# Group flags through TensorE, a later scaling step, joined stores of the context keys and one skipped branch in a decoder layer

**Profiler page.** The page is one execution under the profiler, slowest core; times in us unless marked ns, Lnnn a source line. Parts: engine busy times, 40 slices in busy tenths (PEclk is TensorE's granted clock), DMA queues, the critical chain, the costliest instruction groups (busy, mean ns, idle before and its releaser), DMA issues.

```text
span 1333.5 us, 15435 instructions
## 1 busy us (share of the span) xinstructions
PE 1131.2 (85%) x4976; PEld 544.1 (41%) x5000; DVE 620.0 (46%) x1092; ACT 557.6 (42%) x1161; POOL 607.2 (46%) x495
## 2 busy tenths in 40 slices
PE   6388999999998799997998978998669998770997
PEld 3244444443443334443553424443334453340443
DVE  0157666664555655443455403563426464232354
ACT  0001777774756445443344544452225354310211
POOL 4000666656626375433468645443226374654122
PEclk9666999999998989998999988999779999675999
DMA  8552444342434311343242231213344220106232
GB/s 313 175 172 92 138 120 120 119 144 76 137 129 124 100 44 37 97 152 115 82 126 75 77 115 45 80 54 100 121 149 131 56 52 25 40 2 239 90 108 70
DMA packets 85668, 141.51 MB, mean 106 GB/s; under 512 B 12146, under 2 KB 28146, under 8 KB 85578
## 3 DMA queue, kind: packets, MB, share of 16 engines
q1 hardware_dynamic: 74828, 116.93, 29.1%
q0 software_dynamic: 4544, 14.77, 2.9%
q10 hardware_dynamic: 6208, 8.72, 1.9%
HBM read 89.43 MB, written 51.74 MB: 106 GB/s over the span
## 4 chain that ended last, share of the span: by engine, by line
PE 61%; DMA 12%; DVE 8%; POOL 6%; issue 5%; ACT 3%; SPq 3%; POOLq 0%; DVEq 0%; ACTq 0%
PE ps L1045 9%; PE ps L1004 9%; PE ps L1132 7%; PE ps L1100 7%; PE ps L1023 7%; PE ps L1265 5%; PE ps L1055 4%; POOL area L708 3%; DMA k_sc<-area 3%; DMA q_sc<-area 3%; DVE m_part L1291 2%; PE ps L1009 2%; DMA qst<-q_sc 2%; SPq L366 2%; PE ps L1027 1%
## 5 line engine op out<-in xcount | busy, mean ns | idle before, releaser
L708 POOL TENSOR_TENSOR area<-area 128x512 f32<-128x512 f32 x320 | 398.3, 1276 | 355.2 <-PE ps L1045 339.7
L847 ACT ACTIVATE area<-ps 128x512 f32<-128x512 f32 x640 | 346.2, 599 | 278.8 <-PE ps L1023 150.5
L1291 DVE TENSOR_REDUCE m_part<-ps 128x1 f32<-128x512 f32 x512 | 325.5, 683 | 118.9 <-PE ps L1004 117.8
L1004 PE MATMUL ps<-kst,qst 96*128 96x512 f32 x512 | 250.1, 494 | 50.2 <-DVE m_part L1291 34.8
L1023 PE MATMUL ps<-qst,kst 97*128 97x512 f32 x512 | 192.9, 419 | 19.7 <-ACT area L847 19.7
L1004 PEld LDWEIGHTS ps<-kst,qst 96*128 96x128 f32 x512 | 100.9, 198 | 195.4 <-DVE m_part L1291 109.3
L1045 PE MATMUL ps<-area,vall 128*32 128x512 f32 x1280 | 179.5, 634 | 0.3 <-DVE m_part L1293 0.3
L1023 PEld LDWEIGHTS ps<-qst,kst 97*128 97x128 f32 x512 | 99.5, 196 | 63.2 <-ACT area L847 36.8
L1293 DVE TENSOR_REDUCE m_part<-ps 128x2 f32<-128x512 f32 x128 | 85.7, 682 | 82.1 <-PE ps L1012 55.4
L1009 PE MATMUL ps<-kst,qst 96*128 96x256 f32 x256 | 77.6, 387 | 38.5 <-issue 14.2
L702 POOL TENSOR_TENSOR atta<-atta,dn 128x512 f32<-128x512 f32 x17 | 21.6, 1272 | 177.1 <-DVE dn L1377 177.1
(11 more groups left out here) (153 smaller groups left out, 1087.4 us busy)
## 6 DMA issues: line engine op xcount, KB each, us to landing
q_sc<-area SPq DMA_DIRECT2D x96, 256.0 KB
qst<-q_sc SPq DMA_DIRECT2D x32, 768.0 KB, 6.1
area<-mask_dram SPq DMA_DIRECT2D x64, 256.0 KB, 3.7
xs_sc<-pc POOLq DMA_DIRECT2D x8, 774.0 KB, 12.0
atta<-xs_sc SPq DMA_DIRECT2D x20, 258.0 KB, 2.7
xres<-x_dram SPq DMA_DIRECT2D x16, 256.0 KB, 4.5
x_sc<-xres SPq DMA_DIRECT2D x16, 256.0 KB, 2.2
xres<-x_sc SPq DMA_DIRECT2D x16, 256.0 KB, 3.0
```

Of the source, the lines that this page charges most:

```text
L708: nc.gpsimd.tensor_tensor(probs[slot(2 * q)][:, h, :], probs[slot(2 * q)][:, h, :], probs[1][:, h, :], ALU.add).then_inc(s["dadd"], 1)
L847: nc.scalar.activation(probs[slot(n)][:, h, :], ps[:, (4 * n + h) % 3, :], ACT.Exp, scale=SCALE).then_inc(s["exp"], 1)
L1004: last = mm(ps[:, bank, :], qst[0:R, u % 3, h, i * P:(i + 1) * P], kst[0:R, k * S + half * 512:k * S + half * 512 + 512], start=True, stop ...
L1291: nc.vector.reduce_max(m_part[:, n // 2, n % 2:n % 2 + 1], ps[:, bank, :], AX.X).then_inc(s["a_red"], 1)
```

**Timings so far.**

| | before |
|---|---|
| median of the runs | 1335.59 us |
| the profiled execution's own time | 1335.59 us |
| its span | 1333.5 us |
| PE busy | 1131.2 us (85%) |
| DVE, ACT, POOL busy | 620.0, 557.6, 607.2 us (46%, 42%, 46%) |
| chain that ended last | PE 61%, DMA 12%, DVE 8%, POOL 6%, issue 5% |
| score matmul L1023, 97x128 by 97x512 | 419 ns mean |
| granted clock of TensorE | 0.905 of full speed, mean |

**Reference program.**

```python
def reference(x, ctx, mask, ...):          # x (2, 1024, 512), ctx (2, 2048, 512), all f32
    # self attention: 16 query heads on 4 key heads of width 32, bias on q, k, v, o
    attn = softmax(einsum('bghnd,bhsd->bghns', q, k) * 32 ** -0.5)
    x = layernorm(x + out(attn @ v))
    # cross attention to ctx: 16 heads; keys where mask == 1 are masked out
    scores = einsum('bhqd,bhkd->bhqk', Q, K) / sqrt(32)
    scores = where(mask == 1, -1e9, scores)    # the mask leaves only the tail of the 2048 keys open
    x = layernorm(x + out(softmax(scores) @ V))
    # mixture of 8 experts, each token goes to its best one
    probs = softmax(x @ router_w + router_b)
    y = max(probs) * (x @ expert_w[argmax(probs)] + expert_b[argmax(probs)])
    return layernorm(x + y)
```

**Change tried.** Five things differ. The flags of the key groups were reduced over the partitions by POOL's `partition_all_reduce`; now a job `GR` multiplies them with a column of ones on PE, and DVE compares the sums with 0.5. `scaled` of a unit of self attention is issued on POOL behind the pair sums of the same step, not ahead of them. The first output products `WO` and their transposes `TR` are one step later. The context keys are laid out as (part, head and row, both batches), so that each part is stored by one DMA for both batches, and loaded by three DMAs rather than one. On PE one branch on the larger of both batches' flags stands around the two general branches.

```diff
-            put(4 * t + 5, 1 + i, 0, ("WO", t, i))
-            at[begin(4 * t + 5) + 5 + i, 0].append(("TR", t, i))
+            put(4 * t + 5, 2 + i, 0, ("WO", t, i))
+            at[begin(4 * t + 5) + 6 + i, 0].append(("TR", t, i))
...
+    put(8, 2, 0, ("GR", 0))
...
-        xk_sc = dram("xk_sc", (B * H * R, GK))
+        xk_sc = dram("xk_sc", (3 * D, B * GK))
...
                     else:
-                        for b in range(B):
-                            sp.dma_start(xk_sc[(b * H + 4 * a) * R:(b * H + 4 * a + 4) * R, :].rearrange("(h c d) t -> c h d t", c=3, d=DH)[c],
-                                         src[:, b * GK:(b + 1) * GK]).then_inc(done, 16)
+                        sp.dma_start(xk_sc[c * D + a * P:c * D + (a + 1) * P, :], src).then_inc(done, 16)
...
             def load_cross_keys(b, k):
-                sp.dma_start(kst32[0:R, k * S:(k + 1) * S].rearrange("r (h t) -> r h t", h=4),
-                             xk_sc[(b * H + 4 * k) * R:(b * H + 4 * k + 4) * R, :].rearrange("(h r) t -> r h t", r=R)).then_inc(s[f"k_ld{k}"], 16)
+                for c in range(3):
+                    sp.dma_start(kst32[c * DH:(c + 1) * DH, k * S:(k + 1) * S].rearrange("r (h t) -> r h t", h=4),
+                                 xk_sc[c * D + k * P:c * D + (k + 1) * P, b * GK:(b + 1) * GK].rearrange("(h d) t -> d h t", d=DH)).then_inc(s[f"k_ld{k}"], 16)
...
-                if n == 66:
-                    pool.wait_ge(s["grp_ok"], 1)
-                    nc.gpsimd.partition_all_reduce(grp_r[:, :, :].rearrange("p b g -> p (b g)"),
-                                                   grp_m[:, :, :].rearrange("p b g -> p (b g)"), P, RMAX).then_inc(s["grp_all"], 1)
...
-                if 1 <= u <= 15 and c == 7:
-                    scaled(u - 1)
                 for v in range(15, 31):
                     if n == begin(v + 2 if v < 30 else 32) + (1 if v < 30 else 1):
                         scaled(v)
                 if n % 2 and n < NSTEP:
                     for h in range(4):
                         pair_sum(n // 2, h)
+                if 1 <= u <= 15 and c == 7:
+                    scaled(u - 1)
...
+                elif kind == "GR":
+                    pe.wait_ge(s["grp_ok"], 1)
+                    last = mm(ps[0:1, bank, 0:B * (NG + 1)], ones[:, 0:1], grp_m[:, :, :].rearrange("p b g -> p (b g)"), start=True, stop=True)
...
             def general():
                 dense = dense_flags(pe)
-                for b in range(B):
-                    chain = s[f"dq{b}"]
-                    with pe.If(dense[b]):
+                with pe.If(pe.value_load(tbl[0:1, 4:5], min_val=0, max_val=1)):
+                    for b in range(B):
+                        chain = s[f"dq{b}"]
+                        with pe.If(dense[b]):
...
+                elif job[0] == "GR":
+                    dve.wait_ge(s["mi_mm"], JOB[job] + 1)
+                    nc.vector.tensor_scalar(grp_r[0:1, :, :].rearrange("p b g -> p (b g)"), ps[0:1, BANK_M, 0:B * (NG + 1)], 0.5, None, ALU.is_gt)\
+                      .then_inc(s["mi_free"], 1)
...
             def group_table(b):
                 g = grp_r[0:1, b, :]
-                dve.wait_ge(s["grp_all"], 1)
+                dve.wait_ge(s["mi_free"], JOB["GR", 0] + 1)
...
                     if n == 69:
+                        flag(nc.vector.tensor_tensor(tbl[:, 4:5], fl[:, 0, 2:3], fl[:, 1, 2:3], ALU.max))
                         dve.sem_inc(s["tbl_ok"], 1)
```

More of the change, by code:

```diff
@@ L136, in stored @@
 def stored(n):
-    return sum(96 if HEADS[i][0] == "CK" else 48 for i in range(n % 2, n + 1, 2)) if n >= 0 else 0
+    return 48 * len(range(n % 2, n + 1, 2)) if n >= 0 else 0
 def job_bank(m):
@@ L273, in decoder_layer @@
         fl = sb("fl", [1, 8, NG])
-        tbl = sb("tbl", [1, 4], I32)
+        tbl = sb("tbl", [1, 5], I32)
         two_ones = sb("two_ones", [DH + 1, P], F32R)
@@ L314, in decoder_layer @@
             xl0 xl1 xl2 xl3 o_xb o_add o_st o_ag o_sd o_rs o_y xst0 xst1 xst2 xst3 tr_ok
-            mi_in0 mi_in1 mi_in2 mi_in3 m_scan grp_ok grp_all flag tbl_ok cx_in pc0 pc1 ms0 ms1 m_eq
+            mi_in0 mi_in1 mi_in2 mi_in3 m_scan grp_ok flag tbl_ok cx_in pc0 pc1 ms0 ms1 m_eq
             tr1_ok ro_ok dq0 dq1 dq_ld0 dq_ld1 dx dx_in0 dx_in1 dx_in2 dx_in3 passed
@@ L994, in max_tile @@
                     pe.wait_ge(s[f"q_ld{u % 3}"], 16 * (u // 3 + 1))
-                    pe.wait_ge(s[f"k_ld{k}"], 16 * (u // 8 + 1))
+                    pe.wait_ge(s[f"k_ld{k}"], (16, 32, 80, 128)[u // 8])
                     if u % 8 == 0 and u >= 16:
@@ L1146, in general @@
                 dense = dense_flags(pe)
-                for b in range(B):
-                    chain = s[f"dq{b}"]
-                    with pe.If(dense[b]):
[L1150 to L1160, removed]
-                                    for k in range(KC):
[L1162 to L1189, removed]
-                                        for h in range(4):
[L1191 to L1195, removed]
@@ new lines, in general @@
+                with pe.If(pe.value_load(tbl[0:1, 4:5], min_val=0, max_val=1)):
+                    for b in range(B):
+                        chain = s[f"dq{b}"]
+                        with pe.If(dense[b]):
+                            pe.wait_ge(s["mi_free"], min(JOB[j] for j in STEP_OF if STEP_OF[j] >= BLOCK_STEP))
+                            pe.sem_inc(s["passed"], 1)
+                            with pe.Fori(0, NG) as g:
+                                for m in range(4):
+                                    pe.wait_ge(chain, g * D_G + 2 + 5 * m)
+                                    for k in range(KC):
+                                        last = mm(ps[:, BANK_M, 0:GK], d_w[:, k, :], d_cx[:, k, :], start=(k == 0), stop=(k == KC - 1))
+                                    last.then_inc(chain, 1)
+                                for m in range(4):
+                                    pe.wait_ge(chain, g * D_G + 22 + 4 * m)
+                                    for c in range(2):
+                                        for k in range(KC):
+                                            last = mm(ps[:, BANK_M, c * P:(c + 1) * P], d_cx[:, k, c * P:(c + 1) * P], d_w[:, k, :],
+                                                      start=(k == 0), stop=(k == KC - 1))
+                                    last.then_inc(chain, 1)
+                            with pe.Fori(0, 8) as uu:
+                                n0 = 8 * D_G + uu * D_U
+                                with pe.Fori(0, NG) as g:
+                                    for n in range(8):
+                                        h, f = n // 2, n % 2
+                                        pe.wait_ge(chain, n0 + 5 + g * D_MAX + 2 + 2 * n)
+                                        for i in range(2):
+                                            mm(ps[:, BANK_M, i * GK:(i + 1) * GK], d_q[0:R, h, (2 * f + i) * P:(2 * f + i + 1) * P], d_k[0:R, h, :],
+                                               start=(i == 0), stop=True, skip_group_check=True)
+                                        mm(ps[:, BANK_M, :], neg_ident[:, :], d_mb[:, 2 * f:2 * f + 2, :].rearrange("p i k -> p (i k)"),
+                                           start=False, stop=True, skip_group_check=True).then_inc(chain, 1)
+                                pe.wait_ge(chain, n0 + 5 + 8 * D_MAX)
+                                nc.tensor.transpose(ps[0:16, BANK_M, 0:P], d_run, ident[:, :]).then_inc(chain, 1)
+                                with pe.Fori(0, NG) as g:
+                                    for c in range(2):
+                                        n1 = n0 + 8 + 8 * D_MAX + g * D_OUT + 2 + 12 * c
+                                        for h in range(4):
+                                            pe.wait_ge(chain, n1 + 2 * h)
+                                            mm(ps[:, BANK_M, :], d_k[0:R + 1, h, c * P:(c + 1) * P], d_q[0:R + 1, h, :], start=True, stop=True)
+                                            for i in range(4):
+                                                last = mm(ps[:, BANK_M, i * P:(i + 1) * P], d_mb[:, i, c * P:(c + 1) * P], neg_ident[:, :],
+                                                          start=False, stop=True, skip_group_check=True)
+                                            last.then_inc(chain, 1)
+                                        for n, what in ((8, None), (10, ones)):
+                                            pe.wait_ge(chain, n1 + n)
+                                            for h in range(4):
+                                                last = mm(ps[h * DH:(h + 1) * DH, BANK_M, :], d_v[:, c, h * DH:(h + 1) * DH] if what is None else what[:, 0:DH],
+                                                          d_p[:, h, :], start=True, stop=True, skip_group_check=True)
+                                            last.then_inc(chain, 1)
+                            pe.wait_ge(chain, D_ALL + 1)
```

(1 more changed line is left out.)

**Forecast.** The prediction took PE, 85% busy, to bound the kernel, so only its stops count. Four terms, 10.7 + 6 + 7 + 8 = 31.7 us, were cut to about three quarters, 23 us, giving 1312 us, range 1298 to 1326.

**After the run.** Faster: a run takes 2.4% less time than it did.

| | before | after |
|---|---|---|
| median of the runs | 1333.41 us (now 4 runs, 1329.77 to 1336.79) | 1302.70 us (4 runs, 1298.60 to 1303.43) |
| ratio | | 0.9764, 95% interval 0.9737 to 0.9791 |
| span of the profiled execution | 1333.5 us | 1301.1 us |

The account below looks back on a forecast made before the run.

Parts of the forecast that it names:

- the stores: Stores of the context keys: PE idles 5.69 us behind ACT's wait; half as many stores remove most, 6 us with the clock.
- the reduction: Reduction on POOL, PE idle 8.68 us: replaced by one small matmul, 8.7 us plus 2 us for the clock, 10.7 us.
- the branch: PE's 14.21 us stop where two long bodies are skipped: one jump in place of two saves half, 7 us; least certain.
- The discount to three quarters: On the 31.7 us sum: about three quarters kept, 23 us, as PE is mostly busy and other waits move up.
- The scaling: POOL's 58.2 us wait for broadcast inverses, pair sums queued behind: 5 us near 790 us and 3 us elsewhere, 8 us.
- The later output products: Part of the slower case, 1340 us: later scaling delays them, each of three groups stalling PE some 5 us; slower 0.04.

**Why the prediction was right in its direction and its range, and where its terms missed.**

The prediction was 1312 us, from 1298 to 1326; the measured time is 1302.7 us. It rested on PE being busy 85% of the time, so that only stops of PE count, and named four. All four were real, and the kernel is faster by 31.5 us, near the full sum of 31.7 us. That nearness is luck: the stores were taken at less than half their worth, the reduction and the branch at too much. The discount to three quarters (23 us; three quarters of 31.7 are 23.8) was wrong too, and without it the forecast would have been nearer.

**The main cause is the stores of the context keys.** With the old stores and loads put back alone into the changed kernel it took 13.2 us more; the new ones put alone into the kernel before saved 14.3 us. Of the lead (how far the changed kernel is ahead of the kernel before when both start the same step, 34.7 us at the last step) 14.4 us arise in the five steps with these stores. The prediction had 6 us: it counted the one wait of PE that stood beside a wait of ACT for a store (5.69 us) and took fewer DMAs for the reason. Both were wrong. The old stores keep the DMA engines at about 100 GB/s through all four projection jobs of the context keys, so the loads of the next weights take 7 to 8 us to land in place of 3.4, ACT waits up to 9.8 us for a store, and PE is stopped twice (6.30 and 3.63 us with the old stores put back). The clock is lower around the first stop: 0.68 of full speed from 606 to 616 us of the kernel before, against 1.00 at that place in the changed kernel.

The number of DMAs is not the reason: 24 half-sized stores (64 rows of 2 KB) in the new order took as long as the changed kernel (ratio to before 0.9761 against 0.9764). Nor is the length of the rows: 24 stores with rows of 1 KB in the new order gave 0.9741, while 12 stores with rows of 2 KB in the old order, by head first, gave 0.9845, 10.8 us above the changed kernel. What counts is how a store's target is cut. By head first, in four blocks of 32 rows, a store runs at about 100 GB/s with the 16 DMA engines busy at a share of 0.2 to 0.3; with its 128 rows in one piece it runs mostly at 170 to 310 GB/s. It is not that scattered rows are slow to write: a packet of 2 KB takes 84 ns either way. Four packets move at a time in place of up to sixteen, and the store's semaphore is raised in 5 writes in place of 16. The Trainium skill, "DMA: Bandwidth & Descriptors", section "Why a DMA increments its semaphore by 16 and not by 1", says that a transfer is spread over the largest number up to 16 that divides the slowest dimension of both its sides. By that rule, four heads give four of 16 engines and 128 rows give all 16. The trace agrees: a share of 0.26 at 100 GB/s where only stores cut by head were under way (902 to 912 us of the changed kernel).

**The reduction was sized too high.** The prediction had 10.7 us, the stop of PE (8.68 us) and 2 us for the clock. The stop is gone, but 3.2 us of the 8.0 us that step 68 gained are back by step 71. With POOL's reduction put back alone the trace lost 7.8 us at step 68 and was 6.2 us longer in the end; the medians differ by 2.4 us, less than they are sure of. So the term is worth about 5 to 6 us by the traces, not 10.7. The step that failed is taking a stop of PE at its full length: in the changed kernel PE now waits 4.6 us for DVE's maxima between 440 and 480 us, against 1.0 us between 440 and 490 us before. That DVE no longer gets ahead of PE during a stop is a likely reason for what is given back, but was only read from the waits.

**The branch: the mechanism right, the gain not kept.** The prediction halved the stop of 14.21 us; it is 7.42 us, and 13.35 us with the two branches passed in turn again. But of the lead at step 144 6.0 us are lost at step 145: PE comes early enough that the load of the queries is issued ahead of the small DMA with the row of maxima, which then takes 6.56 us, with PE idle for 4.37 of them. This was read from the two traces and not tried alone. The step that failed is that a stop halved is a gain kept. The lead grew by 3.9 us over both, not 7, and with the two branches passed in turn again the median rose by 3.5 us, within the noise. That a skipped body costs time in proportion to the jumps agrees with the Trainium skill, "Runtime: NRT & Kernel Launch", section "Instruction fetch mechanics": a taken branch whose target is outside what is held must fetch it first. The traces have 16 KB transfers of an instruction queue inside the stop, one with one branch and two with two, and PE goes on 2.9 and 2.7 us behind the last; that they set its length was not tried.

**The scaling was sized about right.** The prediction had 8 us, 5 of them near 790 us. Put back ahead of the pair sums alone it cost 7.2 us by the medians and 14.8 us in the profiled execution, 7.7 of it in the two steps where the prediction looked and 3.6 at steps 55 to 61. In the changed kernel POOL's waits for the broadcast inverses fell from 58.2 to 13.0 us; so 45 us less of that wait were worth 7 to 15 us of the kernel.

**The later output products** were a risk, 5 us for each of three groups, not part of the sum. The lead changed by +1.5, +0.9 and -2.6 us over the steps with these groups, so no group cost 5 us. The first two are no more than executions differ by. The last is a loss. None of the kernels with one of the other four parts put back wins it back, and the kernel before with only the new stores, where these products are not delayed, runs those steps 2.6 us faster than the changed kernel. That points to the delayed products, which were never undone alone. **The discount to three quarters** failed as a step: parts undone alone add up to 13.2 + 7.2 + 2.4 + 3.5 = 26.3 us, each sure to 5 or 6 us, and the whole gain is 31.5, so no loss shows when they come together; the reduction and the branch pay back close to their own places.

**What to carry to other kernels.**

Read a stretch with stores by the DMA rate and busy share, not by the single wait that names the store: here a steady 100 GB/s at a share of 0.26 meant that the transfers' shape left twelve of the 16 DMA engines idle, and the cure was the order of dimensions in DRAM, not the number of DMAs or the length of rows. Put an operation that waits for a DMA behind those on which others wait. Size a stop of PE by the lead at later steps of the two traces, as a stop removed can open the next wait a few microseconds on.

**What the runs showed of the hardware that was not expected.**

- Stores of 256 KB with rows of 2 KB, cut by four heads, ran at 100 to 101 GB/s with the DMA engines at a share of 0.26 to 0.27 (902 to 912 us of the changed kernel, 934 to 945 us of the kernel before). The 96 stores of queries have this shape in both kernels and were left as they are. In the changed kernel, 898 to 912 us, five of them in a row:

```profile
DMA  9998323222222222222222222222222222222222
GB/s 296 243 255 249 126 94 117 94 99 76 88 82 94 99 108 85 82 97 102 102 94 102 105 105 94 105 105 94 111 99 105 99 99 105 105 94 105 105 105 102
```

- Between the old stores of 128 KB with rows of 1 KB, six at a time, SP took 1.25 to 1.29 us to issue any DMA, one of 8 KB too. In the changed kernel the same DMAs took 0.38 to 0.53 us, and between 12 stores of 256 KB, cut by head too, 0.35 to 1.12 us, but 4.43 us once. The length of one issue is thus no measure of the loss: that last kernel was still 10.8 us above the changed one.
- A partition reduction of 0.42 us on POOL came with 6 us of standing still ahead of it and 8 us behind it, in both kernels that had it (5.93 and 8.00 us, 6.06 and 7.66 us). The profile shows no cause for either.
- A DMA of 8 KB took 6.56 us when one of 768 KB was issued 0.02 us ahead of it from another engine, against a median of 3.4 us over the 32 such DMAs of that kernel, of which it was the longest. That the large one was the reason was not tried.
